# A state-space scan and two transformers on one core: GpSimd normalises and adds halves, VectorE copies odd heads, scan rounds of twelve sequences

### Which function is being tuned?

```python
def step(hst, ins):                       # state-space scan, over time
    dt_t, B_t, C_t, x_t = ins
    dA = jnp.exp(dt_t[:, :, None] * A)
    hst = hst * dA + (dt_t * x_t)[:, :, None] * B_t[:, None, :]
    return (hst, jnp.einsum('bds,bs->bd', hst, C_t))
...
mu = jnp.mean(x, axis=-1, keepdims=True)  # each transformer, twice per layer
var = jnp.mean(jnp.square(x - mu), axis=-1, keepdims=True)
h = (x - mu) * jax.lax.rsqrt(var + EPS)   # then scale and shift
...
attn = jnp.einsum('bqhd,bkhd->bhqk', q, k) * scale
attn = jax.nn.softmax(attn, axis=-1)
out = jnp.einsum('bhqk,bkhd->bqhd', attn, v)
x = x + gate * (out @ W_out + b_out)
x = x + gate2 * (gelu(h2 @ W1 + b1) @ W2 + b2)
```

### What does the change do?

In the scan a loop round holds twelve sequences, and ScalarE reads a block's y one step later (seventh index instead of sixth). In both transformers GpSimd multiplies the probabilities by the reciprocal of their sums, in one instruction per head in place of VectorE's two; GpSimd adds the two feature halves of x, of the squares and of the residual, and each mean or variance is then one matmul over the sum; VectorE copies the transposed probabilities of odd heads, ScalarE those of even heads, with a semaphore for each. The allocations of the four sums and the semaphores' names are cut from the diff below.

```diff
@@ -917,6 +917,7 @@
     SEQS = 2 * IC * UNITS
     W = TB + 1
     BEHIND = 6
+    ROUND = 4 * HB
     ROW = P + PAIR
     LROWS = TB // 4
 
@@ -961,9 +962,9 @@
         def sequences(eng, body):
 
             body(0, True, False, 0)
-            with eng.Fori(0, (SEQS - 1) // HB - 1) as g:
-                for q in range(HB):
-                    body(HB * g + (1 + q), False, False, (1 + q) % HB)
+            with eng.Fori(0, (SEQS - 1 - HB) // ROUND) as g:
+                for q in range(ROUND):
+                    body(ROUND * g + (1 + q), False, False, (1 + q) % HB)
             for q in range(HB):
                 body(SEQS - HB + q, False, q == HB - 1, (1 + q) % HB)
 
@@ -1181,7 +1182,7 @@
                     for e in range(NT):
                         k = NT * n + e
                         for j in range(STEPS):
-                            if j == BEHIND and not (first and e < 2):
+                            if j == BEHIND + 1 and not (first and e < 2):
                                 take_y(k - 2, e)
                             if j == 3 and not (first and e < 3):
                                 turned_y(k - 3, *ahead(n, e, -3))
...
@@ -1732,6 +1734,35 @@
                 pool.wait_ge(s["ident"], 1)
                 pool.affine_select(out=ident[:], in_=ident[:], compare_op=ALU.not_equal, fill=1.0, base=0,
                                    pattern=[[-1, P]], channel_multiplier=1).then_inc(s["ident"], 1)
+
+                def add1(n, e):
+
+                    wait(pool, s["x_in"], 16 * n + 16)
+                    pool.tensor_tensor(x1h[:], x[e][:, 0, :], x[e][:, 1, :], ALU.add).then_inc(s["x1h"], 1)
+
+                def add_squares1(n):
+                    wait(pool, s["sq1"], n + 1)
+                    pool.tensor_tensor(q1h[:], h1[:, 0, :], h1[:, 1, :], ALU.add).then_inc(s["q1h"], 1)
+
+                for n in range(2):
+                    add1(n, n)
+                    add_squares1(n)
+
+                def slot(i, e, more, after):
+                    for n in range(HEADS):
+                        at = n % RING
+                        wait(pool, s["recip"], i * HEADS + n + 1)
+                        pool.tensor_tensor(prob[at][:], prob[at][:], rinv[at][:, :, None].to_broadcast([P, 2, T]),
+                                           ALU.mult).then_inc(s["norm"], 1)
+                    wait(pool, s["x2_done"], 2 * i + 2)
+                    pool.tensor_tensor(x2h[:], x2[:, 0, :], x2[:, 1, :], ALU.add).then_inc(s["x2h"], 1)
+                    wait(pool, s["sq2"], i + 1)
+                    pool.tensor_tensor(q2h[:], h2[:, 0, :], h2[:, 1, :], ALU.add).then_inc(s["q2h"], 1)
+                    if after:
+                        add1(i + 2, e)
+                        add_squares1(i + 2)
+
+                slots(pool, slot)
 
             @block.tensor
             def _(pe):
@@ -1762,19 +1793,15 @@
                                                start=(k == 0), stop=(k == FC - 1))
                         mm.then_inc(s["qkv_mm"], 1)
 
-                def mean1(n, e):
-                    pe.wait_ge(s["x_in"], 16 * n + 16)
-                    for k in range(FC):
-                        mm = pe.matmul(ps[:, norm1.bank("mean1"), :], ones[:], x[e][:, k, :],
-                                       start=(k == 0), stop=(k == FC - 1))
-                    mm.then_inc(s["ln_mm"], 1)
+                def mean1(n):
+                    wait(pe, s["x1h"], n + 1)
+                    pe.matmul(ps[:, norm1.bank("mean1"), :], ones[:], x1h[:], start=True, stop=True
+                              ).then_inc(s["ln_mm"], 1)
 
                 def var1(n):
-                    wait(pe, s["sq1"], n + 1)
-                    for k in range(FC):
-                        mm = pe.matmul(ps[:, norm1.bank("var1"), :], ones[:], h1[:, k, :],
-                                       start=(k == 0), stop=(k == FC - 1))
-                    mm.then_inc(s["ln_mm"], 1)
+                    wait(pe, s["q1h"], n + 1)
+                    pe.matmul(ps[:, norm1.bank("var1"), :], ones[:], q1h[:], start=True, stop=True
+                              ).then_inc(s["ln_mm"], 1)
 
                 def scores(i, p):
 
@@ -1791,7 +1818,7 @@
 
                 def turn(i, n, more):
                     wait(pe, s["norm"], i * HEADS + n + 1)
-                    wait(pe, s["pt"], i * HEADS + n - 1)
+                    wait(pe, s["pt_v" if n % 2 else "pt_a"], i * PAIRS + n // 2)
                     if n == 0 and more:
                         wait(pe, s["ln_v"], norm1.taken(i + 1, "mean1"))
                     if n == 1 and more:
@@ -1804,7 +1831,8 @@
 
                 def values(i, p):
 
-                    wait(pe, s["pt"], i * HEADS + 2 * p + 2)
+                    wait(pe, s["pt_a"], i * PAIRS + p + 1)
+                    wait(pe, s["pt_v"], i * PAIRS + p + 1)
                     tt, v = p // PT, p % PT
                     b, tile = tt // MT, tt % MT
                     if v == 0:
@@ -1824,13 +1852,13 @@
                     linear(i, "out1", [(w2[:, k, P:2 * P], hid[:, k, :]) for k in range(MC)])
 
                 pe.wait_ge(s["ones"], 1)
-                mean1(0, 0)
+                mean1(0)
                 var1(0)
                 pe.wait_ge(s["wqkv_in"], 16)
                 pe.wait_ge(s["h1"], 4)
                 project(0, slice(0, qkv.count))
                 wait(pe, s["ln_a"], norm1.taken(0, "var1"))
-                mean1(1, 1)
+                mean1(1)
                 var1(1)
                 pe.wait_ge(s["ident"], 2)
                 if layer == 3:
@@ -1864,12 +1892,12 @@
                         linear(i, f"proj{m}", [(wo[:, k, m * P:(m + 1) * P], o[:, k, :]) for k in range(MT)])
                     if more:
                         project(i + 1, slice(3, 4))
-                    wait(pe, s["x2_done"], 2 * i + 2)
-                    linear(i, "mean2", [(ones[:], x2[:, k, :]) for k in range(FC)])
+                    wait(pe, s["x2h"], i + 1)
+                    linear(i, "mean2", [(ones[:], x2h[:])])
                     if more:
                         project(i + 1, slice(4, 6))
-                    wait(pe, s["sq2"], i + 1)
-                    linear(i, "var2", [(ones[:], h2[:, k, :]) for k in range(FC)])
+                    wait(pe, s["q2h"], i + 1)
+                    linear(i, "var2", [(ones[:], q2h[:])])
                     if more:
                         project(i + 1, slice(6, qkv.count))
                     if first(i):
@@ -1878,8 +1906,9 @@
                     for m in range(MC):
                         linear(i, f"f{m}", [(w1[:, k, m * P:(m + 1) * P], h2[:, k, :]) for k in range(FC)])
                         if m == 3 and after:
-                            wait(pe, s["pt"], (i + 1) * HEADS)
-                            mean1(i + 2, e)
+                            wait(pe, s["pt_a"], (i + 1) * PAIRS)
+                            wait(pe, s["pt_v"], (i + 1) * PAIRS)
+                            mean1(i + 2)
                     if after:
                         var1(i + 2)
                     if first(i):
@@ -1947,12 +1976,12 @@
                                 op = act.activation(prob[at][:, b, :], ps[:, n % SR, b * T:(b + 1) * T], ACT.Exp,
                                                     bias=nmax[at][:, b:b + 1], accum_out=rsum[at][:, b:b + 1])
                             op.then_inc(s["exp"], 1)
-                        if n >= 2 * TURN:
-                            m = n - 2 * TURN
+                        m = n - 2 * TURN
+                        if 0 <= m < HEADS and m % 2 == 0:
                             wait(act, s["t_mm"], i * HEADS + m + 1)
                             wait(act, s["pv"], i * HEADS + m + 1 - TR)
-                            act.copy(probt[m % TR][:], ps[:, SR + m % 2, :].rearrange("p (a t) -> p a t", t=T)
-                                     ).then_inc(s["pt"], 1)
+                            act.copy(probt[m % TR][:], ps[:, SR, :].rearrange("p (a t) -> p a t", t=T)
+                                     ).then_inc(s["pt_a"], 1)
                     square2(i)
                     deviation2(i, more)
                     if more:
@@ -2074,12 +2103,8 @@
                             m = n - NORM
                             wait(dve, s["exp"], i * HEADS + m + 1)
                             at = m % RING
+                            wait(dve, s["norm"], i * HEADS + m + 1 - RING)
                             dve.reciprocal(rinv[at][:], rsum[at][:]).then_inc(s["recip"], 1)
-                            wait(dve, s["recip"], i * HEADS + m + 1)
-                            for b in range(2):
-                                op = dve.tensor_scalar(prob[at][:, b, :], prob[at][:, b, :],
-                                                       rinv[at][:, b:b + 1], None, ALU.mult)
-                            op.then_inc(s["norm"], 1)
                         if n == LATE and not first(i):
                             last_residual(i - 1, 1 - e)
```

(9 more changed lines are left out.)

### Where does the old version spend its time?

How to read it: one execution, slowest core, us unless ns; L and a number is a source line. 1 busy time by engine, 2 the same in 40 slices (tenths; PEclk the granted TensorE clock), 3 DMA queues, 4 the chain that set the end, 5 groups by cost and what they waited for, 6 DMA issues and landing times. The chain is left out here.

```text
span 8305.2 us, 233928 instructions
## 1 busy us (share of the span) xinstructions
PE 7213.0 (87%) x94400; PEld 3879.0 (47%) x94400; DVE 6337.9 (76%) x5597; ACT 5946.5 (72%) x8090; POOL 1364.6 (16%) x799
## 2 busy tenths in 40 slices
PE   7999588888888888888888888887989999989998
PEld 5444344444444444444444444444444444445554
DVE  2555599999999999999999999997444544546554
ACT  2555599999999999999999999995233544445554
POOL 0000132222222222222232322231000000000000
PEclk9999798999988888999999988898999999999999
DMA  4666422222222222222222222223510000000000
GB/s 151 154 148 143 112 68 65 66 65 63 65 66 66 63 66 67 66 66 63 67 66 66 66 62 65 65 69 131 182 44 8 9 8 8 3 31 11 9 11 6
DMA packets 621179, 542.24 MB, mean 65 GB/s; under 512 B 490224, under 2 KB 528752, under 8 KB 606448
## 3 DMA queue, kind: packets, MB, share of 16 engines
q1 hardware_dynamic: 620032, 526.35, 21.8%
HBM read 380.72 MB, written 145.49 MB: 63 GB/s over the span
## 5 line engine op out<-in xcount | busy, mean ns | idle before, releaser
L1266 DVE TENSOR_TENSOR_SCAN s_h<-s_decay,s_h 128x1040 f32<-128x1040 f32 x2048 | 4618.2, 2323 | 166.8 <-ACT s_decay L1190 162.8
L1161 ACT COPY s_h<-s_pb 128x1024 f32<-128x1024 f32 x2048 | 2516.3, 1229 | 232.0 <-PE s_pb L1092 205.1
L1105 PE MATMUL s_py<-s_h,s_cz 128*32 128x128 f32 x32768 | 2516.7, 437 | 1.9 <-DVE s_h L1266 1.9
L1190 ACT ACTIVATE s_decay<-s_pa 128x1024 f32<-128x1024 f32 x2048 | 2177.2, 1063 | 56.8 <-issue 44.4
L1077 PE MATMUL s_pa<-s_dl,s_al 18*128 18x64 bf16 x32768 | 912.7, 198 | 705.4 <-ACT s_decay L1190 564.2
L1105 PEld LDWEIGHTS s_py<-s_h,s_cz 128*32 128x32 f32 x32768 | 1057.3, 126 | 460.5 <-issue 4.7
L1077 PEld LDWEIGHTS s_pa<-s_dl,s_al 18*128 18x128 bf16 x32768 | 662.8, 98 | 1029.5 <-ACT s_decay L1190 907.7
L1092 PEld LDWEIGHTS s_pb<-s_ul,s_bl 18*128 18x128 bf16 x16384 | 494.5, 97 | 1071.3 <-ACT s_h L1161 859.1
L1092 PE MATMUL s_pb<-s_ul,s_bl 18*128 18x128 bf16 x16384 | 870.9, 229 | 70.4 <-issue 54.4
L1233 POOL TENSOR_TENSOR s_h<-s_h,s_one 128x64 f32<-128x64 f32 x384 | 715.2, 1863 | 723.5 <-DVE s_h L1266 723.5
L1221 POOL TENSOR_TENSOR s_cz<-s_cl,s_one 128x128 f32<-128x128 f32 x256 | 318.8, 1245 | 2762.1 <-PE s_py L1105 2750.4
(11 more groups left out here) (218 smaller groups left out, 5977.0 us busy)
## 6 DMA issues: line engine op xcount, KB each, us to landing
s_bl<-B SPq DMA_DIRECT2D x1024, 72.0 KB
s_ul<-U SPq DMA_DIRECT2D x1024, 72.0 KB
s_dl<-D SPq DMA_DIRECT2D x1024, 72.0 KB
s_al<-A SPq DMA_DIRECT2D x256, 144.0 KB
D<-p_dp SPq DMA_DIRECT2D x64, 384.0 KB, 6.5
U<-p_up SPq DMA_DIRECT2D x64, 384.0 KB, 5.6
B<-p_bz SPq DMA_DIRECT2D x144, 128.0 KB, 2.2
SZ<-p_sz SPq DMA_DIRECT2D x16, 1024.0 KB, 5.1
```

Source lines behind the costliest of these rows:

```text
L1105: mm = pe.matmul(py[e % 2][QR * q:QR * q + QR, 0:P], cz[e % 2][:, l * P + QR * q:l * P + QR * q + QR], states, start=(l == 0), stop=(l == ...
L1161: act.copy(out, pb[:].rearrange("p b t d -> p d b t")).then_inc(bu_done, 1)
L1190: act.activation(decay[(STEPS * e + 2 * z + j) % RING][:, :, 1:W], pa[j % 2][:], ACT.Exp).then_inc(exp_done, 1)
L1266: dve.tensor_tensor_scan(seg, decay[(STEPS * e + 2 * z + j) % RING][:].rearrange("p d w -> p (d w)"), seg, 0.0, ALU.mult, ALU.add).then_in ...
```

### What were the times without the change?

| | us |
|---|---|
| median of 3 runs | 8310.11 (8305.58 to 8311.34) |
| profiled execution, its own time | 8306.97 |
| its span | 8305.2 |

### What happened to the run time?

Change in run time: -2.9%.

The changed kernel takes 8064.68 us (median of 4 runs, 8063.28 to 8067.03) beside 8307.85 us for the kernel before on the same chip: 243 us less, ratio 0.9708 with a 95% interval from 0.9691 to 0.9724. The prediction was 8130 us in a range from 8050 to 8235 us.

The account below looks back on a forecast made before the run. VectorE was taken to bound the scan and TensorE the transformers. From 8310 us, 66 (rounds), 30 (later read), 64 (matmuls) and 60 (heads) come off and 40 (GpSimd's additions) goes on: 8130 us, range 8050 to 8235 us.

Parts of the forecast that it names:

- the means and variances: Transformers: halving four kinds of matmuls with ones removes 64 us of TensorE time; GpSimd's additions ahead cost 40 us.
- the heads: Transformers: VectorE copying odd heads and GpSimd normalising return 60 us of turning's 87.2 us of waits for ScalarE's copies.
- the longer rounds: Scan: twelve sequences a round turn 20 rounds into 5; 15 boundaries go, saving 66 us, all on the path.
- the later read of y: Scan: reading y one step later takes a wait out of ScalarE, which feeds VectorE; saves 30 us.
- 256 small gaps of 0.27 us: Scan: VectorE's waits for ScalarE's decay between groups of scans, 69 us in all, half counted as saved.
- GpSimd's fitting in: Transformer heads: GpSimd's 128x512 multiply takes about 1.13 us, which fits beside TensorE's 1.72 us a head.
- TensorE's own work on a head: Transformers: scores, transposes and values keep TensorE about 1.72 us a head.
- The way to a slower kernel: Transformers: GpSimd, slowed by VectorE to 2.3 us a head, paces 512 heads, adding 205 us; near 8385 us; slower 0.09.

### Why the direction and the range held, and where the reasons did not

The main cause of the 243 us is twofold: in the scan, ScalarE no longer stands and waits for y, which is worth the scan's whole 127 us; in the transformers, VectorE and ScalarE are both relieved per head, which is worth about 95 of 111 us. The forecast was 180 us less: 96 in the scan, 24 from the means and variances, 60 from the heads. The runs give 127, 16 and 95 us, and 3 us lie outside these stages.

**The scan: the step that failed is the split of the gain.** The prediction gave 66 us to the longer rounds (15 boundaries between rounds, 4.4 us each) and 30 us to the later read of y. With the later read alone, rounds of three kept, the scan took 4622.9 us; with both it took 4623.9 us; before, 4751.3 us. The later read is worth everything, and beside it the longer rounds are worth nothing that these runs show. Alone, rounds of twelve do save time (scan 4664.0 us, 87 us less), so the two gains are for the most part the same time saved twice over, not terms to be added.

The mechanism, as the traces show it, is the lead of ScalarE. Before, it waited about 0.5 us for y in each block (125.2 us in 241 waits between 1000 and 5500 us), and only 4 times did it find the ring of six decays full. At a boundary TensorE stood twice (54.4 and 38.7 us over 19 boundaries, 4.9 us for each), at most of them ScalarE stood as well (44.4 us in 15 cases, for no wait that the profile shows), and VectorE lost 4.8 us. Which of the two stalls reached VectorE was not separated. With the later read ScalarE's wait for y is gone and it finds the ring full 81 times; six scans of about 2.3 us then cover the stalls. TensorE still stands at all 19 boundaries with rounds of three (54.6 and 30.4 us), ScalarE in 10 cases (36.0 us), and VectorE never notices.

The prediction also counted 256 small gaps of 0.27 us. The trace before had 162 waits of VectorE for ScalarE, 129.1 us together, in those 4500 us; 19 boundaries at 4.8 us are 91 us of it, so the small gaps were about 38 us and not 69. That 66 + 30 = 96 us came as near to 127 us as it did is luck: both terms drew on one pool of 129 us, and the edit that was charged 30 us emptied it alone.

**The means and variances: right in kind.** The prediction took 64 us of matmuls out and put 40 us of waiting for GpSimd in, 24 us net. With the additions taken out of the changed kernel, and everything else kept, the transformers took 16.3 us more. In the traces of both whole transformers the matmuls with ones fell by 55 us (132.8 to 77.5) while TensorE's waits ahead of them rose by 39 us (39.0 to 77.7): an addition of 1.26 to 1.35 us now stands in the chain between the residual and the mean, and between the squares and the variance. So the waits were charged rightly, and the matmuls 9 us too high.

**The heads: right about GpSimd's fitting in, too small about the gain.** The prediction expected 60 us back from the waits ahead of the transposes. With the additions left out and both moves for the heads kept, the transformers took 2123.4 us, 95 us less than the 2218.3 us before: that is what the moves are worth. The waits ahead of the transposes fell by 68 us (89.3 to 21.0 over all 512 heads), so that term was about right; the rest of the gain shows as shorter busy time of the same number of matmuls of the heads (881.9 to 851.6 us).

The moves need each other. With the normalisation put back on VectorE the transformers took 2208.0 us, with all copies put back on ScalarE 2166.8 us, with both moves 2107.1 us; the kernel before with the additions alone would be near 2218 - 16 = 2202 us (worked out, not run). By that, GpSimd's multiply alone is worth about 35 us, the shared copies alone nothing (-6 us), and both 95 us. The pace of one head in the middle of a unit's 32 shows why (first transformer; second in brackets): 1.69 us before (1.67), with VectorE and ScalarE both busy about 87% of the time; 1.79 us (1.72) with half of the copies added to a VectorE that still normalises, and in the first transformer VectorE then works without a gap; 1.63 us (1.63) with GpSimd normalising and ScalarE copying everything; 1.55 us (1.55) with both moves, where TensorE shows no wait on any other engine and is busy for 31.00 of 31 us.

The prediction took 1.72 us for TensorE's own work on a head. That is the sum of the busy times of scores, transposes and values before, 881.9 us over 512 heads. The head at 1.55 us shows that sum to be too long, and so the heads had more to gain than the 87 us of waits; in the changed kernel the same sum is still 1.66 us.

**The way to a slower kernel did not come.** It needed GpSimd at 2.3 us a head under VectorE's load. The multiply took 1.040 to 1.044 us in all 512 cases, inside the pace of 1.55 us, close to the 1.13 us worked out from a product four times as long. Its price was too low as well: the prediction put 2.3 us at 0.4 us above a head of before, and a head took 1.67 to 1.69 us there, so that 512 heads would have cost about 310 us (an estimate) and not 205 us. The Trainium skill's page "GPSIMD Engine Reference", section "Performance versus the Vector engine", gives 4497 ns for an addition of two inputs of 2048 float32 elements, and the trace agrees with 4507 ns for a product of that size.

### What carries over to other kernels?

Where a producer hands work to the bounding engine through a ring, look first at the producer's own waits and then at the stalls: here the first edit gave 127 us by itself, as a producer with a full ring covered the stalls, and fewer stalls alone gave 87 us. Gains that fill the same gaps are not added; the total of the waits of the bounding engine, 129 us here, is the limit for all of them together. When two engines are near the pace of a pipeline, relieving one gives only a part (about 35 of 95 us here), and relieving the other by loading the first gives nothing; both have to move.

### What was not expected of the hardware?

GpSimd is slowed by VectorE's scans and not by VectorE's work on the heads. Its carry of 128x64 elements takes 2277 ns in the median in the gapless scan (2257 to 2377), as long as one scan of about 2295 ns; the multiply of eight times as many elements takes 1041 ns in the transformers. In the kernel before, the same carry took 0.32 us where it fell into a gap of VectorE, here the one between 2398.82 and 2399.31 us, and 2.44 us under the next scans:

```profile
2398.98 0.32 POOL L1233 TENSOR_TENSOR s_h<-s_h,s_one 128x64 f32<-128x64 f32 x1
2403.93 2.44 POOL L1233 TENSOR_TENSOR s_h<-s_h,s_one 128x64 f32<-128x64 f32 x1 [4.63 <-DVE s_h L1266]
```

The same page of the Trainium skill, "GPSIMD Engine Reference", section "Key points", says that GpSimd shares its SBUF interfaces with VectorE and contends with instructions that have two SBUF inputs; the scan is one, and these numbers agree. In the scan this cost nothing, as VectorE did not wait for a carry.

TensorE's mean granted clock between 1000 and 5500 us, as a share of its higher level of 2.4 GHz (the lower is 1.2 GHz), rose with no change to its work: 0.90 before, 0.92 with longer rounds alone, 0.96 with the later read of y alone and in the kernel after. The two with 0.96 are those in which VectorE never stops. With the later read alone, between 2000 and 2460 us, it was 0.74 and 0.75 in the two stretches of 20 us that hold the end of TensorE's stall at a boundary, and 0.91 to 1.00 in the others; before, in the same slices, 0.73 to 1.00. Whether the clock itself gave any of the time was not separated; between the scan and the transformers, where nothing was changed, the stretch took 355.3 us at 0.95 after and 357.6 us at 0.94 before.
